# Rope from copies in SBUF, and a second fill unit that starts at step 10 in smaller parts

## What was changed

The rope first copies both banks to SBUF with two VectorE copies and raises `rpm` behind them; the four products are then made from the copies, two of them in place, with a wait between the products that read a copy and those that overwrite it. The second fill unit (entries 16 to 31) starts at step 10 and not at step 11, in parts of 2, 2, 3, 3, 3, 3 where they were 3, 3, 2, 4, 4.

```diff
-                        lo = (0, 0, 0, 4, 8, 11, 12, 14, 16, 16, 16, 16, 19, 22, 24, 28)[st]
-                        hi = (0, 0, 4, 8, 11, 12, 14, 16, 16, 16, 16, 19, 22, 24, 28, 32)[st]
+                        lo = (0, 0, 0, 4, 8, 11, 12, 14, 16, 16, 16, 18, 20, 23, 26, 29)[st]
+                        hi = (0, 0, 4, 8, 11, 12, 14, 16, 16, 16, 18, 20, 23, 26, 29, 32)[st]
...
-                v.tensor_tensor(out=tq_[0], in0=bank(pa), in1=cos_, op=ALU.mult)
-                v.tensor_tensor(out=tq_[1], in0=bank(pb), in1=sin_, op=ALU.mult)
-                v.tensor_tensor(out=tq_[2], in0=bank(pa), in1=sin_, op=ALU.mult)
-                v.tensor_tensor(out=tq_[3], in0=bank(pb), in1=cos_, op=ALU.mult).then_inc(sem["rpm"], 1)
+
+                v.tensor_copy(out=tq_[0], in_=bank(pa))
+                v.tensor_copy(out=tq_[1], in_=bank(pb)).then_inc(sem["rpm"], 1)
                 v.wait_ge(sem["rpm"], r + 1)
+                v.tensor_tensor(out=tq_[2], in0=tq_[0], in1=sin_, op=ALU.mult).then_inc(sem["rq"], 1)
+                v.tensor_tensor(out=tq_[3], in0=tq_[1], in1=cos_, op=ALU.mult).then_inc(sem["rq"], 1)
+                v.wait_ge(sem["rq"], 4 * r + 2)
+                v.tensor_tensor(out=tq_[0], in0=tq_[0], in1=cos_, op=ALU.mult).then_inc(sem["rq"], 1)
+                v.tensor_tensor(out=tq_[1], in0=tq_[1], in1=sin_, op=ALU.mult).then_inc(sem["rq"], 1)
+                v.wait_ge(sem["rq"], 4 * r + 4)
                 if r >= 2:
                     v.wait_ge(sem[f"sh{par}"], 128 * (r // 2))
                 v.tensor_tensor(out=stag(par, 0, stg), in0=tq_[0], in1=tq_[1], op=ALU.subtract)
```

More of the change, by code:

```diff
@@ L85 @@
         "tp1", "tpa", "tpb", "te1", "tea", "teb", "tabi", "tv", "tabg", "tabs", "tabl", "wv0", "wg0", "wg1", "pwp", "pwv0", "pwv1", "pwv2", "pwv3", "pw1", "pcm", "pcv",
-        "wvps", "mqs", "bb", "bbv", "bbs", "colm", "colv", "rep", "bprow", "vf", "va", "vd", "qm", "rpm", "ro",
+        "wvps", "mqs", "bb", "bbv", "bbs", "colm", "colv", "rep", "bprow", "vf", "va", "vd", "qm", "rpm", "rq", "ro",
         "sh0", "sh1", "sm", "ex", "av", "rc", "hv", "hf", "yn", "yt", "mld0", "mld1", "mm", "mo", "ms", "vones", "wo", "wm", "wq", "wvp",
```

## What the kernel has to compute

```python
def attn_a(x, w_q, w_k, w_v, w_o):          # 16 heads of 64, S = 2048, E = 1024
    q, k, v = heads(x @ w_q.T), heads(x @ w_k.T), heads(x @ w_v.T)
    q, k = rope(q, cos, sin), rope(k, cos, sin)
    # rope: out_r = tr*cos - ti*sin ; out_i = tr*sin + ti*cos  (even/odd parts)
    att = softmax(einsum('bqhd,bkhd->bhqk', q, k) / 8)
    return einsum('bhqk,bkhd->bqhd', att, v) @ w_o.T

x = x + attn_a(layernorm(x))
x = x + complex_ffn(layernorm(x))
x = x + attn_b(layernorm(x))      # single head, decay mask
x = x + complex_ffn(layernorm(x))
```

## The kernel as it stood

| | before |
|---|---|
| median of 3 runs | 2386.41 us |
| profiled execution | 2407.95 us, span 2406.4 us |
| TensorE (PE) busy | 2233.2 us, 93% |
| ScalarE (ACT) busy | 1356.6 us, 56% |
| VectorE (DVE) busy | 1295.8 us, 54% |
| exponentials, L1259 | x1024, 1002.2 us busy, 81.6 us idle ahead of them |
| value and fill matmuls, L628 | x7296, 926.2 us busy |
| score matmuls, L616 | x2048, 417.3 us busy |

### One profiled run, no edit

The page is one execution under the profiler, slowest core; times in us unless marked ns, Lnnn a source line. Parts: engine busy times, 40 slices in busy tenths (PEclk is TensorE's granted clock), DMA queues, the critical chain, the costliest instruction groups (busy, mean ns, idle before and its releaser), DMA issues.

```text
span 2406.4 us, 46266 instructions; the slowest of 8 cores (2380.1 to 2406.4 us)
## 1 busy us (share of the span) xinstructions
PE 2233.2 (93%) x16152; PEld 1103.0 (46%) x16152; DVE 1295.8 (54%) x1763; ACT 1356.6 (56%) x1467; POOL 508.7 (21%) x584
## 2 busy tenths in 40 slices
PE   3699999999899998999978999999987899899998
PEld 2345555554344444444445545555533444444443
DVE  8427776675327553343474556676654755323335
ACT  4169999999932333112343888999998233312220
POOL 5187600001005442211240000000000544211112
PEclk9899999999999999999999888999999999999999
DMA  7855320005422213113233202000040322101112
GB/s 186 149 169 145 94 41 20 19 15 105 85 80 72 87 62 75 40 53 105 80 105 73 42 15 41 19 16 19 18 111 1 139 80 78 53 28 44 53 53 79
DMA packets 65182, 165.56 MB, mean 69 GB/s; under 512 B 13122, under 2 KB 33602, under 8 KB 63044
## 3 DMA queue, kind: packets, MB, share of 16 engines
q1 hardware_dynamic: 46324, 109.11, 13.6%
q0 software_dynamic: 14032, 43.52, 8.9%
q10 hardware_dynamic: 4608, 9.97, 1.3%
HBM read 131.09 MB, written 39.85 MB: 71 GB/s over the span
## 4 chain that ended last, share of the span: by engine, by line
PE 85%; DVE 8%; issue 3%; ACT 2%; DMA 1%; ACTq 1%; POOL 0%; DVEq 0%; POOLq 0%
PE ps L488 42%; PE ps L628 32%; PE ps L616 10%; PE ps L492 1%; DMA arena<-arena 1%; DVE bnst L887 1%; DVE arena L1023 1%; DVE bnst L895 1%; ACT arena L1303 1%; DVE arena L1128 0%; ACTq L1211 0%; DVE arena L918 0%; DVE arena L915 0%; DVE arena L1018 0%; DVE arena L1017 0%
## 5 line engine op out<-in xcount | busy, mean ns | idle before, releaser
L488 PE MATMUL ps<-arena 128*128 128x512 bf16 (+1 forms) x5136 | 1137.1, 378 | 64.2 <-ACT arena L1250 12.5
L1259 ACT ACTIVATE arena<-ps 128x1024 bf16<-128x1024 f32 x1024 | 1002.2, 1025 | 81.6 <-PE ps L616 64.1
L628 PE MATMUL ps<-arena 64*128 64x512 bf16 (+1 forms) x7296 | 926.2, 364 | 19.1 <-DVE arena L1018 11.2
L488 PEld LDWEIGHTS ps<-arena 128*128 128x128 bf16 x5136 | 465.1, 99 | 584.8 <-issue 102.9
L628 PEld LDWEIGHTS ps<-arena 64*128 64x128 bf16 x7296 | 399.5, 95 | 398.2 <-issue 238.7
L616 PE MATMUL ps<-arena 64*128 64x512 bf16 x2048 | 417.3, 389 | 26.7 <-ACT arena L1259 19.5
L1023 DVE RECIPROCAL arena<-arena 128x512 f32<-128x512 f32 x64 | 214.6, 3353 | 6.6
L314 POOL TENSOR_SCALAR rstd<-mv 128x1 f32<-128x1 f32 x96 | 21.6, 225 | 887.7 <-DVE mv L899 887.7
L616 PEld LDWEIGHTS ps<-arena 64*128 64x128 bf16 x2048 | 123.0, 96 | 168.5 <-issue 100.1
L1173 ACT ACTIVATE arena<-ps 128x1024 bf16<-128x1024 bf16 x64 | 65.5, 1024 | 192.4 <-PE ps L492 192.4
L1303 ACT ACTIVATE arena<-ps 128x512 bf16<-128x512 f32 x128 | 76.4, 597 | 151.2 <-PE ps L488 101.9
(11 more groups left out here) (103 smaller groups left out, 1516.4 us busy)
## 6 DMA issues: line engine op xcount, KB each, us to landing
arena<-x SPq DMA_DIRECT2D x48, 512.0 KB, 3.8
xscr<-arena SPq DMA_DIRECT2D x32, 512.0 KB, 2.6
arena<-xscr SPq DMA_DIRECT2D x32, 512.0 KB, 3.8
out<-arena SPq DMA_DIRECT2D x32, 512.0 KB, 2.6
arena<-arena SPq DMA_DIRECT2D x464, 32.0 KB, 1.9
arena<-wqkv_a POOLq DMA_DIRECT2D x7, 1536.0 KB, 13.5
arena<-aexp POOLq DMA_DIRECT2D x32, 256.0 KB, 3.0
arena<-bexp POOLq DMA_DIRECT2D x32, 256.0 KB, 3.3
```

The source lines that it names most:

```text
L488: return t.matmul(out, lhsT, rhs, start=(c == 0), stop=(c == last), skip_group_check=True)
L628: i = t.matmul(banks[w], l_[hf * 64:hf * 64 + 64, :], r_[hf * 64:hf * 64 + 64, :], start=start, stop=stop, tile_position=(hf * 64, 0), ski ...
L1259: c.activation(out=bv(O_P + (k % 6) * 2048, 1024), in_=ps[:, b * 512:(b + 2) * 512], func=AF.Exp, scale=0.125).then_inc(sem["ex"], 1)
```

## Timing with the edit

New time over old: 1.0069, so slower.

The changed kernel takes 2407.23 us (median of 4 runs, 2401.97 to 2408.69). Against the kernel before, the ratio is 1.0069, with a 95% interval of 1.0035 to 1.0103: slower by about 16 us by the ratio (the medians lie 20.8 us apart), outside the forecast range.

What follows compares the result with a forecast made beforehand. The prediction took TensorE and ScalarE, almost equally loaded in attention at about 16.4 us a unit, as the bound. From 2386 us, evened steps gave -7 and early ropes +3, making 2382 us, range 2363 to 2394 us.

Steps and rivals of the forecast that it cites:

- evening out the steps: Second fill unit in attention: largest fill step shrinks from 12 to 10 matmuls, trimming 0.1 to 0.2 us from some 48 units, about -7 us.
- the banks come free about 1.1 us sooner: Rope in attention: two copies hold banks 6 and 7 about 1.3 us, so TensorE hardly waits when fill starts one step sooner.
- the longer rope is hidden in the loop: VectorE in attention: about 1.4 us added a unit, hidden because the value copy behind idles 3.30 us waiting for TensorE.
- of the twelve ropes ahead of the loops only the last ones show: Ahead of attention, six ropes per sequence: only the last of each shows, 1.4 us twice, about +3 us.
- The forecast's own way to a slower result: All twelve early ropes show in full and step 10 waits for banks: 12 x 1.4 = 17 us, partly offset, about 2400 us.
- 2386 - 7 + 3: Whole kernel: 2386 us before, -7 us from evened fill steps, +3 us from early ropes, giving 2382 us.
- the change stays within 2%: Whole kernel: time within 2% of the kernel before, chance 0.94; faster or slower by over 2%, 0.03 each.
- its sign: Whole kernel: a small gain, 2382 us against 2386 us before.

## Afterwards

### Why the prediction was wrong

**The main cause.** The kernel became 0.69% slower, about 16 us, and roughly half of that is one wait. The second fill unit (the filler matmuls that project two value tiles) accumulates in two halves of eight entries, and the first entry of the second half waits until the last of the first has ended. The new parts 2, 2, 3, 3, 3, 3 put that wait inside step 13, where TensorE has nothing to cover it: the step takes 1.30 us from score to score where a like one takes 0.98, and ScalarE stalls 0.28 us in all 48 units that run this fill unit. With only the parts changed to 2, 3, 3, 3, 3, 2, so that the wait falls between two steps, that stall was gone, the unit went from 16.60 to 16.36 us, and 37 steady units lost 9.4 us. In the kernel before, one entry moved so that the wait falls inside a step cost 0.64% by itself. The other half is the copies, outside the steady loop: with the wait on the edge the kernel was still 0.41% slower than before and, at 2397.57 us, above the forecast range. With the old fill steps, and the old rope ahead of both loops and in the first ten units, so that copies were left only where they cost nothing, two runs took 2383.87 and 2385.86 us, no more than the kernel before.

**Forecast: evening out the steps trims 0.1 to 0.2 us from 48 units, about -7 us.** This is the step that failed. It counted the matmuls of each step and took even counts for even time; the wait between the halves was in the code, and the old uneven parts 3, 3, 2, 4, 4 hid it. In place of the gain, 37 steady units grew by 6.6 us. Evened parts with the wait on an edge gave a unit of 16.36 us, the old parts with the new rope one of 16.38 us: evening out itself was worth about 0.02 us a unit. The small gain of the loop, 16.44 to 16.38 us, came with the copies.

**Forecast: the banks come free about 1.1 us sooner, so TensorE hardly waits at step 10.** Right. The two copies end 1.28 us after they begin, where the four products take 2.5 us. With the new steps on the old rope TensorE waited 0.85 us for the banks, and the kernel was slower by 2.5%.

**Forecast: the longer rope is hidden in the loop, since the value copy behind it idles 3.30 us.** Right in the steady units, where 1.56 us of that idle time was left; wrong in the first ten units, in which GpSimd works. The copies turn products of one PSUM and one SBUF input into products of two SBUF inputs, and there two of the four have a median of 1.75 us and not 0.68. In the first unit on core 1 the rope then ran from 153.93 to 163.68 us (9.7 us, before 4.6), and nothing was left of the idle time ahead of the value copy, 3.44 us in the same unit before. The first line below is the kernel before, the rest the one after:

```profile
161.70 0.69 DVE L1037 CAST arena<-ps 128x512 bf16<-128x512 f32 x1 [3.44 <-PE ps L628]
```

```profile
153.93 0.69 DVE L979 COPY arena<-ps 128x512 f32<-128x512 f32 x1 [37.90 <-PE ps L628]
...
156.56 1.75 DVE L983 TENSOR_TENSOR arena<-arena 128x512 f32<-128x512 f32 x1
...
162.59 1.09 DVE L991 TENSOR_TENSOR arena<-arena 128x512 bf16<-128x512 f32 x1
163.61 0.68 DVE L1042 CAST arena<-ps 128x512 bf16<-128x512 f32 x1
```

With the old fill steps and copies in every rope of the loop, units 1 to 9 took 154.9 us; with the old rope put back in the first ten units they took 151.5 us (150.4 before the change). The Trainium skill, "SBUF — State Buffer", section "Who interferes with whom", states that a VectorE instruction with two SBUF inputs contends with a GpSimd instruction that reads SBUF, and one with at most one SBUF input, outside the two-port modes, does not. The 1751 ns of these two products against 677 ns of one that reads PSUM agree with it.

**Forecast: of the twelve ropes ahead of the loops only the last ones show, about +3 us.** Too small where it can be read. Ahead of the second sequence the copies cost 2 to 3 us, where 1.4 was forecast: the stretch took 651.2 to 651.7 us in the three kernels with copies there and 648.4 to 649.5 us in the five without. Ahead of the first, the first score came at 148.5 to 150.4 us with copies and at 143.0 to 147.6 without. That difference is as large as the loss in the loop, but this start hangs on transfers that VectorE waits up to 8.00 us for, single cores of one kernel differ by up to 11 us, and putting the old ropes back there moved it by less than it varies. How much of the 5.5 us belongs to the change stays open.

**The forecast's own way to a slower result** was that all twelve early ropes show in full and step 10 waits for the banks, about 2400 us. Step 10 does not wait, and ahead of the second sequence 2 to 3 us showed of the 8.4 that six ropes at 1.4 us would cost. That this figure lies near the 2407 us measured is luck.

**The sum.** Forecast: 2386 - 7 + 3. Measured in its place: the steady units +6.6 us, which is the wait at +9.4 less the 2.8 that copies and even parts gave with the wait on the edge; units 1 to 9 +2.4; the way into the second sequence +1.9; the first start +5.5. In units 1 to 9 the causes overlap and do not add up: the wait alone, put into the kernel before, cost 3.9 us there, and the copies with the wait on the edge 2.0. That the change stays within 2% was right; its sign and the range were not.

### What to carry to other kernels

When filler work is cut into steps, mark its internal waits first and lay the cuts on them: here a wait at the edge of a step was covered by the other work, and the same wait one entry further in cost a quarter of a microsecond in every unit. Where two engines run to the same step length, as here, even counts can gain little and one gap of 0.3 us can show in every round. Before inputs move from PSUM to SBUF on VectorE, look for what GpSimd does at that time.

### What the runs showed of the hardware

A wait of one matmul pair for the end of the pair just ahead of it cost TensorE 0.32 us when nothing lay between (1.30 against 0.98 us for a step of the same work). One more pair of this size otherwise lengthens a step by 0.11 us: steps with 8, 10 and 12 fill and value matmuls took 0.87, 0.97 and 1.08 us in the kernel before.

The copies of 128 x 512 f32 from PSUM took 0.68 us each, spaced 0.60 us, as much as the products from PSUM that they replaced, so here a copy that only freed a bank cost as much as the arithmetic it stood in for.

The second product of the rope, with two SBUF inputs, took 1.75 us in six cases out of six when a GpSimd tensor operation was running as it began, and 0.68 us in three out of three when GpSimd was issuing DMAs. The other products of two SBUF inputs took between 0.68 and 2.72 us in the same stretch (150 to 300 us, core 1).
